# First batch's layer 0 tail placed earlier in the steps of a four-layer decoder kernel

### What does this kernel compute?

```
# x: (2, 512, 128), ctx_768: (2, 32, 96); 16 heads; layer 0 has heads of 8, layers 1 to 3 heads of 64
def layer0(x, enc):
    h = layernorm(x) * ln1_w + ln1_b
    q, k, v = split(h @ qkv_w + qkv_b)
    x = x + softmax(causal(q @ k.T * scale)) @ v @ proj_w + proj_b     # self-attention
    h = layernorm(x) * ln2_w + ln2_b
    x = x + softmax((h @ q_w + q_b) @ (enc @ k_w + k_b).T * scale) @ (enc @ v_w + v_b) @ out_w + out_b
    h = layernorm(x) * ln3_w + ln3_b
    return x + gelu(h @ mlp1_w + mlp1_b) @ mlp2_w + mlp2_b
x = layer0(x, ctx_768)
x = layer1(x, ctx_768); x = layer2(x, ctx_768); x = layer3(x, ctx_768)  # the same three parts, geglu, heads of 64
```

### What was edited?

The pieces of `first_tail` are given other places: those of the projection one place ahead, the scores of cross-attention at places 4, 4.5, 5 and 5.5, the transposes of its weights from place 7, the last layer norm's parts and the feed-forward two or three places ahead. The gelu of the feed-forward comes at place 15 on ACT, inside unit 7, and its output matmuls at place 16 on PE. On POOL the last `rstd_of` comes at place 16. The matmuls on ones ahead of the last turn are 8 where they were 20.

```diff
--- before.py
+++ after.py
@@ -510,23 +510,23 @@
 
             def first_tail():
                 h, b = FIRST, batch_of(FIRST)
-                yield 1
+                yield 0
                 rstd_of(ln_nth(h, CROSS), b)
-                yield 5
+                yield 4
                 bias_of(ln_nth(h, CROSS), b, cross_bias_row(h))
-                for t, place in enumerate((7, 8, 10, 11)):
+                for t, place in enumerate((6, 7, 7, 8)):
                     yield place
                     pool.wait_ge(c_rec, nth(h, TB, t))
                     p = E4[:, t, :].rearrange("p (h s) -> p h s", s=S)
                     pool.tensor_tensor(p, p, crec[:, t % 2, :].unsqueeze(2).to_broadcast([128, H, S]),
                                        ALU.mult).then_inc(c_norm, 1)
+                yield 11
+                rstd_of(ln_nth(h, FF), b)
                 yield 13
-                rstd_of(ln_nth(h, FF), b)
-                yield 15
                 bias_of(ln_nth(h, FF), b, ff_bias_row(h))
+                yield 16
+                rstd_of(ln_nth(h, ATTN), b)
                 yield 18
-                rstd_of(ln_nth(h, ATTN), b)
-                yield 20
                 hT_lo(0)
 
             def tail(h):
@@ -735,12 +735,12 @@
 
             def first_tail():
                 h, b = FIRST, batch_of(FIRST)
-                yield -1
+                yield -2
                 act.wait_ge(ot0_ready, b + 1)
                 act.activation(OT0, ps[:, F1, :], ACT.Copy).then_inc(ot0_done, 1)
+                yield 2
+                normalise_rows(ln_nth(h, CROSS), b)
                 yield 3
-                normalise_rows(ln_nth(h, CROSS), b)
-                yield 4
                 finish_turn(ln_nth(h, CROSS), b, F1, v0[:, 2:3], v0[:, 3:4])
 
                 def exp(t):
@@ -754,24 +754,24 @@
                     act.activation(P2[:, t % 2, :, :].rearrange("p j t -> p (j t)"), ps[:, F1, :], ACT.Copy)\
                        .then_inc(ct_done, 1)
 
-                for t in range(TB):
-                    yield 6 + t
+                for t, place in enumerate((5, 6, 6, 7)):
+                    yield place
                     exp(t)
                 for t in range(TB):
-                    yield 9 + t
+                    yield 7 + t
                     turned(t)
-                yield 14
+                yield 12
                 normalise_rows(ln_nth(h, FF), b)
+                yield 13
+                finish_turn(ln_nth(h, FF), b, F1, v0[:, 4:5], v0[:, 5:6])
                 yield 15
-                finish_turn(ln_nth(h, FF), b, F1, v0[:, 4:5], v0[:, 5:6])
-                yield 18
                 for j in range(FC):
                     act.wait_ge(f_ready, f_nth(h, 0, j))
                     act.activation(U4[:, j, :], ps[:, FIRST_GATE_BANK[j], :], ACT.Gelu, bias=v0[:, 6 + j:7 + j])\
                        .then_inc(f_gelu, 1)
+                yield 18
+                normalise_rows(ln_nth(h, ATTN), b)
                 yield 19
-                normalise_rows(ln_nth(h, ATTN), b)
-                yield 20
                 act.wait_ge(vec_loaded, 64)
                 finish_turn(ln_nth(h, ATTN), b, F1, vl[:, 0, 0:1], vl[:, 0, 1:2], split=True)
 
@@ -1122,26 +1122,25 @@
                         dve.wait_ge(c_norm, nth(h, TB, t - 2))
                     dve.reciprocal(crec[:, t % 2, :], csum[:, t % 2, :]).then_inc(c_rec, 1)
 
+                yield 4
+                centre(0)
                 yield 5
-                centre(0)
+                centre(1)
+                centre(2)
                 yield 6
-                centre(1)
+                centre(3)
+                sums(0)
                 yield 7
-                sums(0)
-                centre(2)
+                sums(1)
+                sums(2)
                 yield 8
-                centre(3)
-                sums(1)
-                yield 9
-                sums(2)
-                yield 10
                 sums(3)
-                yield 13
+                yield 11
                 dve.wait_ge(co_ready, nth(h, TB, TB - 1))
                 dve.wait_ge(bias_added, bias_nth(h, CROSS))
                 add_rows().then_inc(c_added, 1)
                 ln_stats(b, c_added, nth(h))
-                yield 18
+                yield 16
                 dve.wait_ge(fo_ready, nth(h))
                 dve.wait_ge(bias_added, bias_nth(h, FF))
                 add_rows().then_inc(ff_added, 1)
@@ -1549,19 +1548,19 @@
 
             def first_tail():
                 h, b = FIRST, batch_of(FIRST)
-                yield -1
+                yield -2
                 pe.wait_ge(o0_done, NG)
                 pe.wait_ge(u_done, B)
                 for t in range(TB):
                     mm = pe.transpose(ps[:, F1, t * 128:(t + 1) * 128], O0[:, b * TB + t, :], ident)
                 mm.then_inc(ot0_ready, 1)
-                yield 0
+                yield -1
                 pe.wait_ge(ot0_done, b + 1)
                 for t in range(TB):
                     mm = pe.matmul(ps[:, F0, t * C:(t + 1) * C], OT0[:, t * 128:(t + 1) * 128], w0_proj,
                                    start=True, stop=True)
                 mm.then_inc(op_ready, 1)
-                yield 4
+                yield 3
                 turn_rows(ln_nth(h, CROSS), b, F1)
 
                 def scores_of(t):
@@ -1591,30 +1590,30 @@
                                        start=j == 0, stop=j == 3)
                     mm.then_inc(co_ready, 1)
 
-                for t, place in enumerate((5, 5.5, 6.5, 7.5)):
+                for t, place in enumerate((4, 4.5, 5, 5.5)):
                     yield place
                     scores_of(t)
-                yield 9
+                yield 7
                 turn(0)
                 for t in range(1, TB):
-                    yield 9 + t
+                    yield 7 + t
                     outs(t - 1)
                     turn(t)
+                yield 11
+                outs(TB - 1)
                 yield 13
-                outs(TB - 1)
-                yield 15
                 idle_ones(F1, 10)
                 turn_rows(ln_nth(h, FF), b, F1)
-                yield 16
+                yield 14
                 pe.wait_ge(c_added, nth(h))
                 pe.wait_ge(ln_hT, ln_nth(h, FF))
                 pe.wait_ge(d0_max, round0(UNITS0, 0))
                 for j in range(FC):
                     if j == 2:
-                        yield 16.5
+                        yield 14.5
                     pe.matmul(ps[:, FIRST_GATE_BANK[j], :], w0_m1[:, j * 128:(j + 1) * 128], hT[:, cols_of(b)],
                               start=True, stop=True).then_inc(f_ready, 1)
-                yield 18
+                yield 16
                 for j in range(FC):
                     pe.wait_ge(f_gelu, nth(h, FC, j))
                     for t in range(TB):
@@ -1622,7 +1621,7 @@
                                        start=j == 0 and t == 0, stop=j == FC - 1, skip_group_check=True)
                 mm.then_inc(fo_ready, 1)
                 yield 19
-                idle_ones(F1, 20)
+                idle_ones(F1, 8)
                 turn_rows(ln_nth(h, ATTN), b, F1)
 
             def tail(h):
```

### What did one profiled run look like?

How to read it: one execution, slowest core, us unless ns; L and a number is a source line. 1 busy time by engine, 2 the same in 40 slices (tenths; PEclk the granted TensorE clock), 3 DMA queues, 4 the chain that set the end, 5 groups by cost and what they waited for, 6 DMA issues and landing times.

```text
span 1043.2 us, 17484 instructions
## 1 busy us (share of the span) xinstructions
PE 982.9 (94%) x6771; PEld 577.7 (55%) x6771; DVE 646.1 (62%) x1306; ACT 583.0 (56%) x878; POOL 613.1 (59%) x522
## 2 busy tenths in 40 slices
PE   8899998899899999999999999999999999999978
PEld 5655545545465654556545665554655566555546
DVE  4766661467656676676766658567586655856452
ACT  3465645355855457664575646765457664665422
POOL 5224232166767586686767567768576656675621
PEclk9899999999999999999999999999999999999999
DMA  3230101000022000011001200000000000000000
GB/s 92 71 113 21 47 20 41 0 2 1 1 72 72 1 1 2 1 41 41 1 1 40 71 1 1 1 1 1 2 1 1 31 1 1 2 1 11 1 1 11
DMA packets 14082, 21.42 MB, mean 21 GB/s; under 512 B 1840, under 2 KB 11664, under 8 KB 13328
## 3 DMA queue, kind: packets, MB, share of 16 engines
q1 hardware_dynamic: 12848, 19.77, 6.2%
q10 hardware_dynamic: 1056, 0.52, 0.2%
q0 software_dynamic: 96, 0.00, 0.1%
HBM read 17.67 MB, written 0.52 MB: 17 GB/s over the span
## 4 chain that ended last, share of the span: by engine, by line
PE 68%; DVE 12%; ACT 10%; POOL 5%; issue 3%; DMA 1%; SPq 0%; POOLq 0%; ACTq 0%; DVEq 0%
PE ps L1983 12%; PE ps L1966 11%; PE ps L1942 4%; PE ps L1633 4%; PE ps L1928 3%; ACT xhat L668 3%; PE ps L1895 3%; ACT room L922 2%; PE ps L1770 2%; POOL rstd L455 2%; PE ps L1733 2%; DVE stats L1004 2%; PE ps L1501 2%; PE ps L1489 2%; PE ps L1464 2%
## 5 line engine op out<-in xcount | busy, mean ns | idle before, releaser
L1300 DVE TENSOR_REDUCE mcol<-ps 128x2 f32<-128x1024 f32 x192 | 233.7, 1217 | 146.8 <-PE ps L1942 145.6
L922 ACT ACTIVATE room<-ps 128x1024 f32<-128x1024 f32 x192 | 196.6, 1024 | 179.6 <-PE ps L1971 94.0
L585 POOL TENSOR_TENSOR Psum<-Psum,room 128x1024 f32<-128x1024 f32 x94 | 223.4, 2377 | 35.0 <-ACT room L922 31.7
L1983 PE MATMUL ps<-room,V 128*32 128x512 f32 x1536 | 193.2, 598 | 0.0
L581 POOL TENSOR_TENSOR Psum<-room 128x1024 f32<-128x1024 f32 x48 | 113.6, 2367 | 129.9 <-PE ps L2004 101.6
L1966 PE MATMUL ps<-QK,KD 64*128 64x512 f32 x576 | 100.6, 426 | 5.7 <-ACT room L922 4.7
L1966 PE MATMUL ps<-QK 64*128 64x512 f32 x576 | 103.4, 408 | 0.0
L1942 PE MATMUL ps<-QK 64*128 64x512 f32 x384 | 83.1, 427 | 2.0 <-DVE mcol L1300 1.7
L1983 PEld LDWEIGHTS ps<-room,V 128*32 128x32 f32 x1536 | 40.2, 109 | 70.0 <-issue 61.5
L1966 PEld LDWEIGHTS ps<-QK 64*128 64x128 f32 x576 | 50.7, 184 | 38.5 <-issue 29.4
L707 ACT ACTIVATE room<-ps 128x1024 f32<-128x1024 f32 (+2 forms) x48 | 42.4, 883 | 51.9 <-PE ps L1489 51.8
(11 more groups left out here) (244 smaller groups left out, 1917.2 us busy)
## 6 DMA issues: line engine op xcount, KB each, us to landing
wraw<-in_w_attn SPq DMA_DIRECT2D x3, 1024.0 KB, 5.9
wx<-in_w_cross SPq DMA_DIRECT2D x3, 1024.0 KB, 7.9
room<-in_w_attn SPq DMA_DIRECT2D x3, 1024.0 KB, 5.8
wc<-in_w_ctx SPq DMA_DIRECT2D x3, 768.0 KB, 6.0
wf<-in_w_ff SPq DMA_DIRECT2D x3, 768.0 KB, 5.9
QK<-hTl SPq DMA_DIRECT2D x32, 64.0 KB, 2.0
wqk<-in_w_qk SPq DMA_DIRECT2D x8, 129.0 KB, 2.3
wf<-in_w SPq DMA_DIRECT2D x1, 768.0 KB, 7.5
```

Of the source, the lines that this page charges most:

```text
L585: ins = pool.tensor_tensor(Psum[:, :, :], Psum[:, :, :], Pt[:, c % 2, s, :, :], ALU.add)
L922: act.activation(Pt[:, c % 2, s, :, :], ps[:, S0:S0 + 2, :], ACT.Exp, scale=SCALE).then_inc(s_exp, 1)
L1300: dve.tensor_reduce(mcol[:, :, t], ps[:, M0:M0 + 2, :], X, ALU.max, negate=True).then_inc(d_max, 1)
L1983: mm = pe.matmul(ps[own, O_BANK, :], V[:, c % 2, s, own], Pt[:, c % 2, s, j // 2, :], start=s == 0, stop=s == TB - 1)
```

### How long did it take before?

| what | before |
|---|---|
| median of 3 runs | 1045.34 us (1043.45 to 1049.11) |
| profiled execution's own time | 1044.95 us |
| its span in the trace | 1043.2 us |
| granted TensorE clock, mean of the span | 0.995 |
| PE busy | 982.9 us (94%) |
| DVE, ACT, POOL busy | 646.1, 583.0, 613.1 us |
| 150 to 162 us: PE, DVE, ACT, POOL busy | 10.68, 4.50, 5.83, 5.89 of 12.00 us |
| 162 to 174 us: the same | 10.71, 1.84, 5.08, 4.33 of 12.00 us |
| 174 to 186 us: the same | 9.71, 2.56, 7.75, 3.23 of 12.00 us |

### What was predicted before the run?

PE was taken as close to full, with layer 0 ending in a chain PE only waits in. Output matmuls 4.1 us sooner, less 3.1 us given back, net 1.0 us: 1044.3 us, range 1039.5 to 1048.5 us.

### Faster or slower?

Change in run time: +0.94%.

The changed kernel takes 1055.67 us (median, 1054.36 to 1059.73) against 1046.68 us of the kernel before, measured beside it: a ratio of 1.0094, 95% interval 1.0074 to 1.0113. It is slower, by about 9 us; forecast were 1044.3 us and no change that counts. The profiled execution took 1059.54 us, its span is 1057.8 us, and the mean granted clock of that span is 0.981 where it was 0.995.

The account below looks back on a forecast made before the run.

Parts of the forecast that it names:

- no change that counts: Whole kernel: time within 0.5% of before, chance 0.61; faster by over 0.5% 0.22, slower by over 0.5% 0.17.
- The gates of the feed-forward (its first matmuls) would end some 5 us sooner: Feed-forward gates, ending at 173.4 us before: some 5 us sooner, as tail work of PE moves ahead of unit 7.
- the count of the moved pieces: PE ahead of unit 7: estimate from the order of the pieces, giving gates some 5 us sooner, not 2 whole steps.
- The scores at half steps: Four cross-attention scores: may stall PE one or two us for VectorE, about cancelled by a stall or two that goes.
- The strongest way to slower: Unit 7's last mask: PE, idle almost 4 us, gets half clock some 10 us, costing about 5 us: 1050 us.
- The tail from the gates on: Gates to output matmuls' end 7.7 us, layer norm 5.6 us, then 3.1 us in series before the turn.

Follow-up runs that it names:

- the first four experiments: Changed kernel with ones in five waits 1050.06 us, in unit 7's last waits 1053.24, feed-forward at old places 1053.76; kernel before with projection one place ahead 1047.48.

### Why was the prediction wrong?

The main cause of the slowdown is an order on VectorE that the new places brought: the centring of the second block of cross-attention rows stood behind two maxima of the next unit, and the sums of the first block behind two more and the fourth block's centring. TensorE waited 2.1 us for the one and 2.4 us for what followed the other, and behind these waits its granted clock was 0.50 from 143 to 149.5 us and from 156.5 to 159.6 us. With VectorE's order alone mended (these centrings and sums one place sooner, no matmul changed) the kernel took 1045.00 us instead of 1055.67 us, 0.9982 (0.9968 to 0.9995) of the kernel before.

- **The gates of the feed-forward (its first matmuls) would end some 5 us sooner.** They ended 5.2 us later (178.63 against 173.40 us). This failed, for the reason of the next point; the count of the moved pieces did not, since with VectorE's order mended the gates ended at 167.80 us, 5.6 us sooner than before.
- **The scores at half steps might stall TensorE by one or two us for VectorE, which other stalls that go would about cancel.** This is the step that failed. The first stall was foreseen, and about at the size named (2.1 us); that it passes down the chain was missed. The second block's centring was late, so the fourth block's scores were late, so its centring was; the first block's sums, ready to be taken from 138.9 us, stood behind that on VectorE until 152.9 us, and the first turn (transpose) of the weights waited 2.4 us for GpSimd's division by them. And a stall was priced as its own length alone. Waits of 4.5 us and 5.4 us of half clock behind them make the 9.9 us by which this stretch shrank when the order was mended. With matmuls on ones, whose results are not used, put into all the waits, and nothing that TensorE waits for made sooner, the kernel took 1050.06 us instead of 1055.67 us: the half clock is a cost of its own beside the waits.
- **The strongest way to slower was the right mechanism in the wrong place.** Half the clock was foreseen behind the last mask of unit 7, for some 10 us, and priced at about 5 us. It came there: a wait of 3.2 us for GpSimd, then 0.51 from 190.5 to 197.4 us. It cost 2.4 us, as filling these waits alone showed (30.8 us from unit 7's first scores to layer 1's first projection instead of 33.2). The same was not asked of the stalls in the middle, where it cost more (some 5 us). That the 1050 us named for this case lie nearer to the measured 1055.67 us is luck.
- **The tail from the gates on was sized well.** From the gates' end to the end of the output matmuls 7.7 us were estimated (0.8 us more than before, which makes those matmuls 4.2 us sooner and not 4.1, a slip without weight) and 7.4 us measured; from there to the normalised rows 5.6 and 5.5 us; from these rows to the turn 3.1 us, against 4.9 us at half clock and 2.9 us in the kernel with VectorE's order mended and matmuls on ones in the last two waits (181.55 to 184.44 us). There the turn began 1.5 us sooner than before (184.44 against 185.92 us), where 1.0 us was forecast, and that kernel took 1043.59 us, 0.9968 (0.9949 to 0.9987) of before. The gain that the places can bring is small, and it is there once the long waits are gone or filled.
- **The second table load inside unit 7**, a natural suspect, is not the main cause: with the feed-forward put back to its places of before the kernel still took 1053.76 us, 1.0079 (1.0044 to 1.0114) of before.

The clock moved between two levels, 0.50 and 1.00 in the slices between the edges, and where rows can be compared the matmuls took twice as long at the lower one (1.02 and 1.97 us). The Trainium skill, page "TensorE: Matmul & The Clock Gate", section "What's actually happening", says that TensorE runs at 1.2 or at 2.4 GHz and that activity brings the higher; the trace agrees, with the lower level behind each of the long waits.

VectorE stood idle for 1.69 and 1.78 us (to 138.15 and 140.62 us), though the scores of the second block were ready at 137.1 us, since the instructions ahead of the centring waited. The Trainium skill, page "TensorE: Matmul & The Clock Gate", section "Architectural detail: the array is 16× 32×32, not 1× 128×128", says that VectorE's queue is strictly first in, first out; the trace agrees with these two idle times.

What stays open: with matmuls on ones in all the waits, 3.3 us of loss stay by the ratio, while in its profiled execution, at a mean clock of 0.997, layer 1 begins only 1.6 us later than before (191.19 against 189.62 us). Its other executions had mean clocks down to 0.987; where they lost it was not seen.

### What carries over to other kernels?

When pieces are moved ahead in a fixed order of issue, follow each wait of the busiest engine to the engine that ends it, and look at what stands ahead of the awaited piece in that engine's own order: here a few lines of VectorE moved by one place were worth about 11 us. Price a new wait of TensorE by what runs behind it at half the clock too, since that came to more than the waits themselves (5.4 us beside 4.5 us), and ask it of every new wait, not of the longest alone. Matmuls on ones kept the clock here but cost their own time where they outlast the wait, so taking the wait away is better than filling it (1045.00 us against 1050.06).

### What did the runs show of the hardware that was not expected?

- Short waits, too, were followed by the lower clock: behind two waits of 0.77 and 0.87 us with 0.66 us of work between them it was 0.53 from 129 to 132.5 us in the changed kernel, and behind waits of 0.76 and 0.87 us 0.50 from 127 to 130.4 us in the kernel with the projection alone moved ahead. The kernel before had single waits of 0.8 to 1.0 us in the same region at 1.00, and even two of 0.97 and 0.72 us with 0.43 us of work between them, ahead of its output matmuls, were followed by 1.00 from 176.5 to 190 us. So the length of such short waits alone does not tell; what does, no run here shows. The work between those two, in the kernel before:

```profile
175.34 0.43 PE L1501 MATMUL ps<-room 128*32 128x128 f32 x8 [0.97 <-POOL room L478]
```

- The time of one and the same kernel goes with its granted clock. The executions of the kernel before beside the first four experiments took 1043.3 to 1044.3 us at a mean clock of 0.998 and 1049.0 to 1049.6 us at 0.990. A difference of a few us between the spans of two single traces is within that; the 10.9 us between the kernels before and after at the first projection of layer 1 are not.
- VectorE was not slowed with TensorE: its subtraction for a block of scores (L1112) took 0.69 us at 143.26, inside a slow stretch, and 0.69 us at 135.76, outside.
